# Deeper rings between softmax exponentials and value matmuls, and output normalisation on another engine, in a macaron transformer block

### What is the reference?

```python
x = x + 0.5 * ffn(layernorm(x), ...)
x = x + attn(layernorm(x), w_kv_down, w_kv_up, w_q, w_out)
x = x + 0.5 * ffn(layernorm(x), ...)

# attn
kv = (x @ w_kv_down) @ w_kv_up          # k and v, 16 heads of 64
att = softmax(where(causal, (q @ k.T) * 64 ** -0.5, -inf))
return (att @ v) @ w_out

# ffn: 2 shared experts (their mean) and the top 2 of 8 experts, hidden size 512
h = gelu(x @ W1[e] + b1[e]);  y[e] = h @ W2[e] + b2[e]
return mean(shared y) + sum(softmax weight of the token's two best gates * y[e])
```

### What does the change do?

The value matmuls run three steps behind the scores instead of two, the output copy four instead of three, the inversion eight instead of six, and the output projection fifteen instead of fourteen. `prob` gets three slots (two before), `prob_hi` six (four) and `prob_lo` four (two). The multiplication by the inverse sums leaves VectorE's program and stands in GpSimd's, for the last pair between the splits of the W1 matrices. The new slots lie in the rows of the second layer's first low W2 matrices and in the last group of the residual; so that group is stored to DRAM and loaded again, and GpSimd makes all ten low W2 matrices a second time (four before). The diff is cut to its core.

```diff
-    WEIGH_LAG, COPY_LAG, INVERT_LAG, NORM_LAG, PROJECT_LAG, RETURN_LAG = 2, 3, 6, 12, 14, 16
+    WEIGH_LAG, COPY_LAG, INVERT_LAG, NORM_LAG, PROJECT_LAG, RETURN_LAG = 3, 4, 8, 13, 15, 16
+    HI_RING, LO_RING, PROB_RING = 6, 4, 3
...
         MAX_AT = {"A": DH + 1, "B": 0}
-        prob_hi = w1_hi_flat[:, T:2 * T].rearrange("p (r c) -> p r c", c=BANK)
-        prob_lo = w1_hi_flat[:, 2 * T:2 * T + 2 * BANK].rearrange("p (r c) -> p r c", c=BANK)
+        w1_slots = w1_hi_flat[:, T:2 * T + 2 * BANK].rearrange("p (r c) -> p r c", c=BANK)
+        w2_slots = w2_lo_own[:].rearrange("p e h d -> p e (h d)")
+        prob_hi = [w1_slots[:, i, :] for i in range(4)] + [w2_slots[:, i, :] for i in range(2)]
+        prob_lo = [w1_slots[:, 4 + i, :] for i in range(2)] + [w2_slots[:, 2 + i, :] for i in range(2)]
         k_cross = {"A": xnT_lo, "B": sb("k_cross_B", [P, T], F32R)}
...
         v_stage = hbuf[:, 2:4, :].rearrange("p a (b d) -> p (a b) d", d=DH)
-        prob = hbuf[:, 0:2, :]
+        prob = [hbuf[:, i, :] for i in range(2)] + [resid[:, TILES - GQ:TILES, :].rearrange("p a c -> p (a c)")]
         oT = hbuf[:, 4:4 + GROUPS, :]
...
+        resid_rest = nc.dram_tensor("resid_rest", [P, GQ, P], F32).ap()
         def w2_lo(e):
-            if e < W2_KEPT:
-                return w2_lo_kept[:, e, :, :]
-            at = (e - W2_KEPT) * HID
+            if e < W2_OWN:
+                return w2_lo_own[:, e, :, :]
+            at = (e - W2_OWN) * HID
             return v_B[:, at:at + HID].rearrange("p (h d) -> p h d", d=P)
...
         CR_GELU, CR_Y, CR_YA, CR_HS = HT, 2, 8, 2 * HT
-        CR_ST, CR_PV, CR_O, CR_MX, CR_OP, CR_PS = 2, 4, 2, 2, 1, 2
+        CR_ST, CR_PV, CR_O, CR_MX, CR_OP, CR_PS = 2, HI_RING, 2, 2, 1, PROB_RING
         UNITS = 2 * GROUPS
...
             def load_w2(f, e):
-                n = e if f == 0 else ALL + e - W2_KEPT
+                n = f * ALL + e
                 if n >= 2:
...
             load_wpair(0)
+            sp.wait_ge(ffn_added, GROUPS)
+            sp.dma_start(resid_rest, resid[:, TILES - GQ:TILES, :]).then_inc(resid_stored, 16)
             duplicate("A", 0)
...
                     sp.wait_ge(hi_ready, PIECES * 2 * PAIRS)
+                    for e in range(2):
+                        load_w2(1, e)
                     for e in range(T // HID):
...
             pair_body(PAIRS - 1, last=True)
+            sp.wait_ge(prob_split, 2 * NS * PAIRS + CR_PS)
+            sp.dma_start(resid[:, TILES - GQ:TILES, :], resid_rest).then_inc(resid_loaded, 16)
             spread_inverse(PAIRS, -1)
             for e in range(T // HID, ALL):
                 load_w1(1, e)
-            for e in range(W2_KEPT, W2_KEPT + 2):
-                load_w2(1, e)
-            store_weights(1)
-            for e in range(S, ALL):
+                load_w2(1, e - 2)
+                if e == 5:
+                    store_weights(1)
+                if e >= 5:
+                    spread_weight(1, 0, e - 3)
+            for e in range(ALL - 3, ALL):
+                if e >= ALL - 2:
+                    load_w2(1, e)
                 spread_weight(1, 0, e)
-                if S + 2 <= e < S + 4:
-                    load_w2(1, e - S - 2 + W2_KEPT + 2)
             spread_weights(1)
...
                 pool.wait_ge(w2_loaded[e], 16 * f + 16)
-                pool.wait_ge(w2_hi_ready, e + 1)
+                if f == 0:
+                    pool.wait_ge(w2_hi_ready, e + 1)
                 pool.tensor_tensor(w2_lo(e), w2_raw(e), w2_hi[:, e, :, :].bitcast(F32),
...
+            def normalise(p, u):
+                unit, g = UNITS * p + u, u % GROUPS
+                lo, hi = HALF["AB"[u // GROUPS % 2]]
+                pool.wait_ge(inv_spread, 16 * unit + 16)
+                if p > 0 and 0 <= u < GROUPS:
+                    pool.wait_ge(op_mm, GROUPS * (p - 1) + g + 1)
+                pool.tensor_tensor(oT[lo:hi, g, :], raw[0:DH, u % 2, :], inv_all[u % 2][:], ALU.mult)\
+                    .then_inc(normalised, 1)
+                pool.wait_ge(normalised, unit + 1 + CR_O)
             def pair_body(p, last=False):
                 for m in range(PIECES):
                     split_lo("B", 2 * p + 1, m, p)
                 for half in range(len(V_SLOTS)):
                     split_v_B(p, half)
+                for u in range(-1 if p > 0 else 0, GROUPS - 1):
+                    normalise(p, u)
                 if not last:
                     for m in range(PIECES):
                         split_lo("A", 2 * p + 2, m, p + 1)
+                for u in range(GROUPS - 1, UNITS - 1):
+                    normalise(p, u)
+                    if last and u < UNITS - 3:
+                        if u == GROUPS - 1:
+                            pool.wait_ge(pv_mm, 2 * NS * p + NS + CR_PV)
+                        for e in range(2 * (u - GROUPS + 1), 2 * (u - GROUPS + 1) + 2):
+                            split_w1(e)
+                        pool.wait_ge(w1_lo_ready, ALL + 2 * (u - GROUPS + 2))
             for m in range(PIECES):
                 split_lo("A", 0, m, 0)
             for p in range(0, PAIRS - 1):
                 pair_body(p)
             pair_body(PAIRS - 1, last=True)
-            pool.wait_ge(pv_mm, 2 * NS * (PAIRS - 1) + NS + CR_PV)
-            for e in range(T // HID):
-                split_w1(e)
-            rstd(2)
+            rstd(2, range(GROUPS - 1))
+            pool.wait_ge(rstd_ready, 3 * GROUPS - 1)
+            normalise(PAIRS, -1)
+            rstd(2, [GROUPS - 1])
             pool.wait_ge(pv_mm, 2 * NS * PAIRS + CR_PV)
+            lo_w2(1, 0)
             for e in range(T // HID, ALL):
                 split_w1(e)
                 if e == T // HID:
                     second_choice(1)
-            for e in range(W2_KEPT, ALL):
+                lo_w2(1, e - T // HID + 1)
+            for e in range(ALL - T // HID + 1, ALL):
                 lo_w2(1, e)
...
                     act.wait_ge(st_mm, 2 * NS * p + n + 1)
-                    act.wait_ge(prob_split, 2 * NS * p + n - 2 + 1 + CR_PS)
-                    act.activation(prob[:, n % 2, 0:width], bank[n % 2][:, 0:width], ACT.Exp, scale=SCALE)
-                    act.wait_ge(pv_mm, 2 * NS * p + n - 4 + 1 + CR_PV)
-                    act.activation(prob_hi[:, n % 4, 0:width], bank[n % 2][:, 0:width], ACT.Exp, scale=SCALE)\
+                    if first and n == 2:
+                        act.wait_ge(resid_stored, 16)
+                        act.wait_ge(xn_ready, 2 * GROUPS)
+                    act.wait_ge(prob_split, 2 * NS * p + n - PROB_RING + 1 + CR_PS)
+                    act.activation(prob[(2 * NS * p + n) % PROB_RING][:, 0:width], bank[n % 2][:, 0:width], ACT.Exp, scale=SCALE)
+                    act.wait_ge(pv_mm, 2 * NS * p + n - HI_RING + 1 + CR_PV)
+                    act.activation(prob_hi[(2 * NS * p + n) % HI_RING][:, 0:width], bank[n % 2][:, 0:width], ACT.Exp, scale=SCALE)\
                        .then_inc(exp_done, 1)
...
-            def normalise(p, u):
-                unit, g = UNITS * p + u, u % GROUPS
-                lo, hi = HALF["AB"[u // GROUPS % 2]]
-                dve.wait_ge(inv_spread, 16 * unit + 16)
-                if not (isinstance(p, int) and p == 0) and 0 <= u < GROUPS:
-                    dve.wait_ge(op_mm, GROUPS * (p - 1) + g + 1)
-                dve.tensor_tensor(oT[lo:hi, g, :], raw[0:DH, u % 2, :], inv_all[u % 2][:], ALU.mult)\
-                   .then_inc(normalised, 1)
             def add_projected(p, g):
...
                 dve.wait_ge(exp_done, 2 * NS * p + n + 1 + CR_ST)
-                dve.wait_ge(pv_mm, 2 * NS * p + n - 2 + 1 + CR_PV)
-                dve.tensor_tensor(prob_lo[:, n % 2, 0:width], prob[:, n % 2, 0:width],
-                                  prob_hi[:, n % 4, 0:width].bitcast(F32), ALU.subtract).then_inc(prob_split, 1)
+                n += 2 * NS * p
+                dve.wait_ge(pv_mm, n - LO_RING + 1 + CR_PV)
+                dve.tensor_tensor(prob_lo[n % LO_RING][:, 0:width], prob[n % PROB_RING][:, 0:width],
+                                  prob_hi[n % HI_RING][:, 0:width].bitcast(F32), ALU.subtract).then_inc(prob_split, 1)
...
                         invert(p, u)
-                    u = unit_ended(n - NORM_LAG)
-                    if u is not None and not (first and u < 0):
-                        normalise(p, u)
                     u = unit_ended(n - PROJECT_LAG - 1)
...
             apply(2, 2)
-            normalise(PAIRS, -1)
             add_projected(PAIRS - 1, GROUPS - 1)
+            dve.wait_ge(resid_loaded, 16)
             return_group(GROUPS - 1)
...
                     y_at = (f * GROUPS + g) * ALL + e
-                    if f == 0 or e >= W2_KEPT:
-                        pe.wait_ge(w2_lo_ready, f * (ALL - W2_KEPT) + e + 1)
+                    pe.wait_ge(w2_lo_ready, f * ALL + e + 1)
                     pe.wait_ge(h_split, y_at * HT + HT + CR_HS)
...
                 hi, lo = v_hi_one[h][:, j, :], v_lo_0[h][:, j, :]
```

(16 more changed lines are left out.)

### What did one profiled run look like?

The page is one execution under the profiler, slowest core; times in us unless marked ns, Lnnn a source line. Parts: engine busy times, 40 slices in busy tenths (PEclk is TensorE's granted clock), DMA queues, the critical chain, the costliest instruction groups (busy, mean ns, idle before and its releaser), DMA issues.

```text
span 1590.4 us, 22898 instructions
## 1 busy us (share of the span) xinstructions
PE 1487.8 (94%) x6972; PEld 1050.1 (66%) x6972; DVE 1237.5 (78%) x2221; ACT 1169.4 (74%) x2302; POOL 275.0 (17%) x233
## 2 busy tenths in 40 slices
PE   8999996899989999999999998998999986999998
PEld 6788884566656656656666665665665654788886
DVE  7977776687977887889788788797788866877776
ACT  5888883378678676786776867867777673888886
POOL 4400002432031030220211203203103021500000
PEclk8999998799999999999999999999999997999999
DMA  2411110132431432424324324243143332311111
GB/s 89 134 34 40 46 38 0 32 36 8 37 42 8 38 31 22 37 14 39 35 14 39 18 29 44 9 37 42 8 38 18 30 37 27 88 41 40 36 36 46
DMA packets 47941, 57.17 MB, mean 36 GB/s; under 512 B 14864, under 2 KB 30914, under 8 KB 45762
## 3 DMA queue, kind: packets, MB, share of 16 engines
q1 hardware_dynamic: 47840, 55.95, 26.8%
HBM read 28.94 MB, written 1.18 MB: 19 GB/s over the span
## 4 chain that ended last, share of the span: by engine, by line
PE 74%; DMA 9%; DVE 7%; issue 5%; ACT 4%; SPq 1%; POOL 0%; DVEq 0%; ACTq 0%; POOLq 0%
PE bank L1194 7%; DMA sums<-raw 7%; PE bank L1121 6%; PE bank L1171 6%; PE bank L1196 6%; PE bank L1195 6%; PE bank L1172 6%; PE bank L1031 5%; PE bank L978 5%; PE bank L1033 5%; PE bank L1032 5%; PE bank L979 5%; PE bank L980 5%; PE bank L1093 4%; PE bank L1098 2%
## 5 line engine op out<-in xcount | busy, mean ns | idle before, releaser
L651 ACT ACTIVATE hbuf<-bank 128x512 f32<-128x512 f32 (+3 forms) x640 | 342.5, 535 | 252.8 <-PE bank L1172 110.3
L904 DVE TENSOR_TENSOR w_hi<-hbuf,w_hi 128x512 fp32r<-128x512 f32 (+3 forms) x640 | 424.9, 665 | 100.2 <-ACT w_hi L653 57.5
L840 DVE TENSOR_REDUCE max_part<-bank 128x1 f32<-128x512 f32 (+3 forms) x640 | 378.5, 602 | 67.6 <-PE bank L1124 39.8
L653 ACT ACTIVATE w_hi<-bank 128x512 fp32r<-128x512 f32 (+3 forms) x640 | 340.2, 532 | 0.0
L573 ACT ACTIVATE hbuf<-bank,b1T 128x512 f32<-128x512 f32 x320 | 225.0, 703 | 57.8 <-PE bank L980 47.5
L1194 PE MATMUL bank<-w_hi,w_lo 128*65 128x512 f32 (+1 forms) x320 | 130.1, 407 | 30.9 <-DVE w_hi L904 29.3
L798 DVE TENSOR_TENSOR q_rows_B<-hbuf,q_cross_B 128x512 fp32r<-128x512 f32 x160 | 115.3, 728 | 52.3 <-ACT q_cross_B L575 51.8
L798 DVE TENSOR_TENSOR k_rows_B<-hbuf,k_cross_B 128x512 fp32r<-128x512 f32 x160 | 115.0, 729 | 44.5 <-ACT k_cross_B L575 44.4
L1121 PE MATMUL bank<-w_lo,w_hi 65*128 65x512 f32 (+2 forms) x320 | 138.9, 448 | 1.1 <-DVE max_part L840 0.5
L1171 PE MATMUL bank<-w_hi,w_lo 67*128 67x512 f32 (+1 forms) x320 | 128.0, 400 | 9.7 <-ACT w_hi L653 6.1
L1194 PE MATMUL bank<-w_hi,v_B 128*65 128x512 f32 (+1 forms) x320 | 124.7, 390 | 12.6 <-DVE w_hi L904 12.5
(11 more groups left out here) (155 smaller groups left out, 2863.6 us busy)
## 6 DMA issues: line engine op xcount, KB each, us to landing
qk_stage<-w_rows SPq DMA_DIRECT2D x64, 256.0 KB, 3.2
qk_stage<-in_L_ffn_W SPq DMA_DIRECT2D x28, 256.0 KB, 2.9
xnT_lo<-w_lo SPq DMA_DIRECT2D x8, 512.0 KB, 8.4
xnT_hi<-w_hi SPq DMA_DIRECT2D x8, 512.0 KB, 10.0
w_lo<-raw SPq DMA_DIRECT2D x32, 128.0 KB, 6.3
k_cross_B<-k_rows_B SPq DMA_DIRECT2D x8, 512.0 KB, 6.2
q_cross_B<-q_rows_B SPq DMA_DIRECT2D x8, 512.0 KB, 7.9
gate<-raw SPq DMA_DIRECT2D x32, 128.0 KB, 6.4
```

Source lines behind the costliest of these rows:

```text
L651: act.activation(prob[:, n % 2, 0:width], bank[n % 2][:, 0:width], ACT.Exp, scale=SCALE)
L653: act.activation(prob_hi[:, n % 4, 0:width], bank[n % 2][:, 0:width], ACT.Exp, scale=SCALE)\
L840: dve.reduce_max(max_part[:, i, part:part + 1], bank[ring[c % len(ring)]][:, 0:width], axis=AX.X)\
L904: dve.tensor_tensor(prob_lo[:, n % 2, 0:width], prob[:, n % 2, 0:width], prob_hi[:, n % 4, 0:width].bitcast(F32), ALU.subtract).then_inc(p ...
```

### How fast was the old version?

| what | value |
|---|---|
| time, median of 3 runs | 1590.5 us (1590.42 to 1594.34) |
| time of the profiled execution | 1592.22 us |
| span of its trace | 1590.4 us |
| TensorE (PE) busy | 1487.8 us, 94% |
| VectorE (DVE) busy | 1237.5 us, 78% |
| ScalarE (ACT) busy | 1169.4 us, 74% |
| GpSimd (POOL) busy | 275.0 us, 17% |
| PE busy in 360 to 1200 us, seven stretches of 120 us | 113.93, 116.10, 114.35, 115.08, 114.97, 115.11, 114.74 us |
| PE busy in 1260 to 1330 us, 1330 to 1400 us | 58.98 us, 58.30 us |
| DMA of a W1 or W2 expert matrix, 256 KB, from issue to landing | 2.9 us |
| DMA of an inverse row spread into `inv_all`, 128 KB, from issue to landing | 6.3 to 6.4 us |

### What was expected?

TensorE was taken to bound the attention stage, busy 114 to 116 us of every 120. From 1590.5 us, minus 30 gained, plus 13 stall, plus 1 late work: 1574.5, predicted as 1574 us, range 1560 to 1590.

### What happened to the run time?

Run time went up by 3.2%.

The changed kernel takes 1645.37 us in the median (1638.98 to 1647.88, 4 runs), the kernel before 1592.42 us (1590.42 to 1596.33, 4 runs). The ratio is 1.0319, 95% interval 1.0298 to 1.034: slower by 3.2%, where faster by 1% was forecast. The profiled executions differ by 46.8 us (spans 1590.4 and 1637.2 us); the one after is the fastest of its four.

What follows compares the result with a forecast made beforehand.

Steps and rivals of the forecast that it cites:

- Its inverse arrives in time in the ordinary pairs.: Attention, all pairs but the last: the inverse sums reach GpSimd soon enough for its multiplication; no cost counted.
- I count 30 us gained: Attention: value matmuls a step further behind and deeper rings remove most TensorE waits, chiefly 41.8 us for low probabilities.
- waits for the exponentials: Attention scores: as the two score banks stay, some removed waits reappear here, 7.8 us before; no separate size given.
- The stall in the last pair: Last attention pair: TensorE waits once, 13 us, while GpSimd splits two late-loaded W1 matrices before multiplying unit 4.
- The entry into the second mixture layer: Around the second mixture layer: last multiplication on GpSimd and extra low W2 matrices add perhaps 1 us, most hidden.
- The multiplication on GpSimd: Attention normalisation: taking it off VectorE helps the gain; about 1.3 us each on GpSimd, an engine 17% busy.

### Why was the prediction wrong?

It forecast 1574 us, a gain of 1%; the kernel takes 1645.37 us, ratio 1.0319 (1.0298 to 1.034).

**The main cause.** In the ordinary pairs the inverse sums now come too late for the output projection, which needs the normalised output. The change moved the inversion two steps back (six to eight) and the projection only one (fourteen to fifteen), so seven steps lie between them in place of eight. From the reciprocal to the landed inverse it takes 8.3 us, and GpSimd's multiplication 1.3 to 1.5 us more, but TensorE is ready 8.2 us behind the reciprocal. TensorE runs in program order and stands mostly 1.1 to 1.6 us, three or four times a pair: 33.4 us over the run outside the last pair's long wait. With the inversion moved to seven steps alone these waits fell to 2.5 us and the time to 1617.84 us, 27.5 us less.

**"Its inverse arrives in time in the ordinary pairs."** This is the step that failed. It was asserted and not worked out. The rows were there: the spread of the inverse alone takes 6.3 us from issue to landing, and in the trace before the reciprocal stood 10.7 us ahead of the projection, with some 8.2 us of that used by the transfers and 0.7 by the multiplication. That left 1.8 us. One full step is 1.4 us and the multiplication is 0.6 us longer on GpSimd, so the one step lost was already enough to leave nothing. The time between fell by more than a step, by 2.5 us to 8.2 us: with the inversion at seven steps and all else as changed it was 10.0 us, so the inversion's step is 1.8 us of it, and 0.7 us are lost to the other new lags. Why these take 0.7 us was not traced.

**"I count 30 us gained" from the third step and the rings.** Wrong also, and by all of it. The 41.8 us for which TensorE waited for the low part of the probabilities were two kinds. Counted in the timeline of before, 50 of them, each under 0.8 us, make 14.2 us; the other 27.5 us are waits of up to 3.4 us, 15 of these 18 right behind a reciprocal at which VectorE stood for the row of sums. A step more of lag removes the short kind (0.4 us after) and leaves the long one (25.9 us), since that is VectorE's own wait and all it does behind it is late. The short waits came back at the two score banks: waits for the exponentials went from 7.8 to 17.7 us, and with the lags of before put back in the changed kernel they were 7.8 us again. The prediction had named this without a number. With both faults mended, the inversion at seven steps and the splits of the last pair later, attention took 1012.3 us against 1011.6 us before the change: no gain of the deeper pipeline shows. The clock may have taken a share: the waits for VectorE above 0.8 us were then fewer and longer (eleven with 29.7 us, up to 3.8 us, against 18 with 27.5 us), and behind one of 2.9 us, for example, TensorE's granted clock was 0.50 from 480 to 485 us. Reckoned as lost time by one minus the granted clock in stretches of 5 us, this is 21 us over attention in that trace and 11 us before, an estimate and an upper bound, since it counts time in which TensorE stands. How much of a gain it took was not tested.

**The stall in the last pair, 13 us forecast.** The mechanism was right: GpSimd splits two W1 matrices, loaded behind the gather of unit 5's inverse, ahead of the multiplication that TensorE needs. The wait is 17.1 us, and with the splits moved behind two multiplications the time fell by 15.2 us. The wait is made up of 1.3 us to the gather (1.1 forecast), 4.9 us from the gather to the issue of the first W1 matrix (2.9 forecast), 5.7 us from that issue to the cast (2.9 forecast), 3.9 us for the two splits (4.8 forecast) and 1.3 us for the multiplication. The term mis-sized is thus the load. In the queue the spread and two W2 loads stood between gather and load. The 2.9 us for the load itself were the median of the routed experts' matrices; those loaded here are of the shared experts, which in the trace before took 6.4 us at this place (window 1290 to 1330 us).

**The entry into the second mixture layer, 1 us forecast.** From the last copy to the end it takes 6.1 us more, 4.1 us of it one wait for a low W2 matrix that was kept before the change and is now made again behind a late W1 matrix. The multiplication on GpSimd has no part in it: in the kernel before with that alone moved, this stretch is 263.2 us against 264.0. The remaking of the W2 matrices comes with the memory that the deeper rings took; that their W1 matrix is late comes with the new order of the queue, and no run parts the two. Right behind the wait TensorE's granted clock is 0.50 (1428 to 1430 us), the lower of its two levels, 1.2 GHz; it is back at 1.00 from 1431 us, and in the trace before it is 1.00 at the same place (1365 to 1385 us). In the four stretches of 1 us from 1427 us it is 0.73, 0.50, 0.50 and 0.57, which makes about 1.7 us lost, an estimate; by it the one wait and what follows it make up 5.8 of the 6.1 us.

**The multiplication on GpSimd.** It was forecast to help. With the inverse in time it neither helps nor costs as far as can be told: moved alone in the kernel before, it gave 1593.43 us against 1595.57 us, ratio 0.9992 (0.9978 to 1.0007). In the changed kernel with the late inverse, putting it back on VectorE made things worse, 1655.26 us: VectorE then stood 106.2 us for the inverse. In the median it takes 1286 to 1309 ns on GpSimd and 684 ns on VectorE. The Trainium skill, page "GPSIMD Engine Reference", section "Performance versus the Vector engine", gives a ratio of 1.96 for a two-input operation on 2048 elements; the traces agree with 1.9 on 512.

**The sum.** Late inverse 27.5, splits in the last pair 15.2, entry into the second mixture layer about 6, deeper pipeline 0: 49 us, against 53 us between the medians (1645.37 - 1592.42). The last 4 us are inside the spread of the runs and were not traced. The traces close without them: attention is 42.4 us longer, and 0.7 us longer with both faults mended.

### What carries over to other kernels?

A lag is one end of an interval. When a pipeline is made deeper, write down for each chain of transfers the interval between its producer's and its consumer's slots, in us at the pitch of the fastest steps, and hold it against what the chain takes. Sort the waits that a deeper lag is to remove by length first: it removes short ones due to order, but not those in which the producing engine itself stands for a transfer; there the remedy would have to be on the transfer, or on the order in its queue, which no run here tried. Work put into another engine's program must be checked for what it stands behind there, above all at the ends of a loop.

### What did the runs show of the hardware?

- A row of 2 KB took 9.6 us from issue to release where two copies of 512 KB had been issued just ahead of it on the same queue (598.49 to 608.04); the median of these rows in the same trace is 2.9 us from issue to landing. The Trainium skill, page "DMA: Bandwidth & Descriptors", section "Queues, rings and completion order", says that each DMA engine takes the descriptors of a queue in ring order; the trace agrees, as the three land in the order of issue, 7.6, 9.0 and 9.5 us behind it (about 604.4, 606.8 and 608.0).
- Matmuls of 128x512 are listed with 0.39 to 0.40 us each but start 0.23 to 0.24 us apart (690.59, 690.83 and 691.06 us in the trace after). A step of six of them lasts 1.4 us (score matmuls at 690.59 and 691.98). Whoever adds up the listed durations gets 2.4 us and sees slack where there is none.
- A wait of TensorE can cost more than its own length. Behind the wait of 17.1 us its granted clock was 0.50 from 1334 to 1338 us, and behind that of 4.1 us it was 0.50 from 1428 to 1430 us; ahead of the latter (1412 to 1423 us) it had been 1.00.
